# First tokens stored from ScalarE's queue, third piece taken later, experts' weights loaded and split at attention's beginning

### Which function is being tuned?

```python
h = patchify(x) @ W.T + b                        # 128 x 16 x 64
h = concatenate([h, txt], axis=1)                # 128 x 93 x 64
h = h + window_attention(layernorm(h))           # 8 heads of 8, windows of 64
h = h + experts(layernorm(h))                    # 8 experts, 64 -> 256 -> 64, top 2 of a gate
h = h + time_mix(layernorm(h))                   # RWKV-like mixing over the 93 positions
h = h + mlps(layernorm(h))                       # a shared MLP and top 2 of 4 experts
```

### What was edited?

The first two pieces are stored by ScalarE's own queue, right after it has copied them. The third piece's bias, turn and copy, and the flipped time weights, go into attention's step -3, and its store follows the load of the rest of the weights in the SyncE queue; that load no longer waits for anything and is issued behind the first loads. The second half of images and text is loaded behind the store of the third piece. ScalarE makes the four high parts of `w1` at the ends of steps -3 and -2; VectorE splits the gate's weights and makes the four low parts in step -2, ahead of its first maxima. All of that is gone from attention's last steps and from the passage to the experts.

```diff
--- before.py
+++ after.py
@@ -434,11 +434,12 @@
 
     def load_rest(self, sp):
         k = self.k
-
-        sp.wait_ge(self.s_put[2], self.WAVES[2] * 16)
+        sp.dma_start(k.c32[:, FIRST_COLS:F32_COLS], self.a_f32[:, FIRST_COLS:F32_COLS]).then_inc(self.s_rest, 16)
+
+    def load_second_half(self, sp):
+        k = self.k
         sp.dma_start(self.pixels[:, 1, :, :, :, :], self.a_x[1]).then_inc(self.s_pix[3], 16)
         sp.dma_start(k.H[PATCHES:T, B // 2:B, :], self.a_txt[:, B // 2:B, :]).then_inc(self.s_txt[2], 16)
-        sp.dma_start(k.c32[:, FIRST_COLS:F32_COLS], self.a_f32[:, FIRST_COLS:F32_COLS]).then_inc(self.s_rest, 16)
 
     def turn_time(self, pe, out):
         pe.wait_ge(self.s_first, 16)
@@ -812,6 +813,13 @@
         def steps(i, p, meanwhile=None):
             q = 1 - p
             columns(i + 3, q)
+            if isinstance(i, int) and i == -3:
+                em.turn(pe, 2, bank[O])
+                em.turn_time(pe, bank[TA])
+            if isinstance(i, int) and i == -2:
+
+                pe.wait_ge(em.s_tok, em.EARLY)
+                pe.wait_ge(em.s_first_copies, 2)
             turn_inverses(i, p)
             project(i - 1, q)
             queries_keys(i + 3, q)
@@ -834,13 +842,10 @@
             em.multiply(pe, 1, bank[S[1]])
             em.turn(pe, 1, bank[TB_])
             em.multiply(pe, 2, bank[S[2]])
-            em.turn(pe, 2, bank[O])
-            em.turn_time(pe, bank[XV])
-
-            pe.wait_ge(em.s_tok, em.EARLY)
+
+            pe.wait_ge(em.s_tok, 2)
             pe.wait_ge(em.s_halves, 16)
             pe.wait_ge(em.s_spl, em.FIRST_SPLITS)
-            pe.wait_ge(em.s_first_copies, 2)
             pe.wait_ge(s_set, SETS)
 
         return head, steps, project
@@ -932,30 +937,35 @@
         def steps(i, p):
             q = 1 - p
             n.high_by_scalar(act, i + 3, q)
+            if isinstance(i, int) and i == -3:
+                em.bias(act, 2, bank[S[2]])
             place_keys(i + 2, p)
             place_values(i + 1, q)
             copy_probs(i, p, 1)
             copy_probs(i, p, 0)
             columns(i + 3, q)
+            if isinstance(i, int) and i == -3:
+                em.copy(act, 2, bank[O])
+                act.wait_ge(em.s_first_products, 2)
+                nc.scalar.activation(k.time[:, :], bank[TA][0:T, 0:T], ACT.Copy).then_inc(em.s_first_copies, 1)
             copy_inverses(i)
             exps(i + 1, q, 2)
             exps(i + 1, q, 1)
             exps(i + 1, q, 0)
             copy_probs(i, p, 2)
             place_queries(i + 3, q)
-            if isinstance(i, int) and NG - 6 <= i < NG - 2:
-                em.large_weights(act, (i - NG + 6) * em.PART)
+            if isinstance(i, int) and -3 <= i < -1:
+                for part in range(2):
+                    em.large_weights(act, (2 * (i + 3) + part) * em.PART)
 
         def head():
             em.bias(act, 0, bank[S[0]])
             em.copy(act, 0, bank[TA])
+            em.put(act, 0)
             em.scale_projection(act)
             em.bias(act, 1, bank[S[1]])
             em.copy(act, 1, bank[TB_])
-            em.bias(act, 2, bank[S[2]])
-            em.copy(act, 2, bank[O])
-            act.wait_ge(em.s_first_products, 2)
-            nc.scalar.activation(k.time[:, :], bank[XV][0:T, 0:T], ACT.Copy).then_inc(em.s_first_copies, 1)
+            em.put(act, 1)
 
             act.wait_ge(em.s_spl, em.FIRST_SPLITS)
             act.wait_ge(s_set, SETS)
@@ -1105,11 +1115,11 @@
             sums(i + 1, q, 1)
             sums(i + 1, q, 0)
             other_pads(i + 1, q)
+            if isinstance(i, int) and i == -2:
+                em.gate_weights(dve)
+                for part in range(4):
+                    em.low_of_large(dve, part * em.PART)
             maxima(i + 2, p, 1)
-            if isinstance(i, int) and i == NG - 5:
-                em.gate_weights(dve)
-            if isinstance(i, int) and NG - 4 <= i < NG - 2:
-                em.low_of_large(dve, (i - NG + 4) * em.PART)
 
         def second_half():
             em.arrived(dve, NG // 2)
@@ -2175,9 +2185,9 @@
         @block.sync
         def _(sp):
             em.load(sp)
-            for piece in range(em.EARLY):
-                em.put(sp, piece)
             em.load_rest(sp)
+            em.put(sp, 2)
+            em.load_second_half(sp)
             for piece in range(em.EARLY, len(em.PIECES)):
                 em.put(sp, piece)
             spread = e_sync(sp)
@@ -2335,10 +2345,8 @@
             pipeline(dve, a, -6, 2, NG - 6, NG - 3, pause_at=ARRIVED, pause=second_half)
             a(NG - 2, 0, lambda: e_choose(0, *range(12)))
             a(NG - 1, 1)
-            em.low_of_large(dve, 2 * em.PART)
             e_moments(2, 0)
             a_normalise(NG - 1, 1)
-            em.low_of_large(dve, 3 * em.PART)
             e_choose(1, *range(6))
             e(0, 0, lambda: a_add(NG - 1, 1))
             em.mix_weights(dve)
```

### What did one profiled run look like?

The page is one execution under the profiler, slowest core; times in us unless marked ns, Lnnn a source line. Parts: engine busy times, 40 slices in busy tenths (PEclk is TensorE's granted clock), DMA queues, the critical chain, the costliest instruction groups (busy, mean ns, idle before and its releaser), DMA issues.

```text
span 975.5 us, 39262 instructions
## 1 busy us (share of the span) xinstructions
PE 930.5 (95%) x12180; PEld 727.9 (75%) x12180; DVE 827.4 (85%) x3295; ACT 769.2 (79%) x1944; POOL 500.8 (51%) x1009
## 2 busy tenths in 40 slices
PE   5699999999989999999999999989999999999996
PEld 3367666666669999999999998878888566666664
DVE  2798999999968888888888878779999888888884
ACT  1688999999868788788887887869997777777773
POOL 2776778878732323323323333258886445444541
PEclk9699999999989999999999999979999999999997
DMA  6800000000012222222232222300000000000000
GB/s 218 282 7 10 3 2 1 0 0 0 2 33 66 66 77 81 63 63 64 69 84 69 63 63 66 83 16 1 0 0 2 7 18 16 14 13 16 16 15 18
DMA packets 18224, 41.21 MB, mean 42 GB/s; under 512 B 5217, under 2 KB 8961, under 8 KB 17614
## 3 DMA queue, kind: packets, MB, share of 16 engines
q1 hardware_dynamic: 18152, 40.31, 14.2%
HBM read 36.34 MB, written 3.43 MB: 41 GB/s over the span
## 4 chain that ended last, share of the span: by engine, by line
PE 59%; ACT 4%; DVE 4%; issue 4%; POOL 1%; DVEq 1%; ACTq 0%; POOLq 0%
PE bank L1424 16%; PE bank L1404 16%; PE bank L1938 5%; PE bank L1917 3%; PE bank L1692 3%; PE bank L1667 3%; PE bank L1948 2%; PE bank L1704 2%; PE bank L1983 2%; ACT m_wt L1337 2%; PE bank L1188 2%; PE bank L1439 1%; ACT m_h L2023 1%; ACT m_h L2032 1%; PE bank L1680 1%
## 5 line engine op out<-in xcount | busy, mean ns | idle before, releaser
L1487 ACT ACTIVATE e_hidden<-bank,consts 128x372 f32<-128x372 f32 x512 | 264.0, 567 | 70.3 <-PE bank L1404 68.4
L1424 PE MATMUL bank<-e_hidden,consts 128*64 128x186 f32 x2048 | 210.7, 321 | 0.1
L1404 PE MATMUL bank<-x_columns,w_hi 128*64 128x372 f16 x1024 | 170.7, 322 | 0.0
L1404 PE MATMUL bank<-x_columns,w_lo 128*64 128x372 f16 x1024 | 170.2, 321 | 0.0
L1424 PEld LDWEIGHTS bank<-e_hidden,consts 128*64 128x64 f32 x2048 | 156.5, 136 | 6.6 <-issue 0.7
L359 POOL TENSOR_TENSOR norm_parts<-normed,norm_parts 93x256 f16<-93x256 f32 x128 | 85.8, 671 | 138.2 <-DVE norm_parts L341 115.2
L271 POOL TENSOR_TENSOR var_eps<-variances,eps 93x4 f32<-93x4 f32 x96 | 37.5, 391 | 195.8 <-DVE variances L259 185.5
L1537 DVE SCALAR_TENSOR_TENSOR e_weighed<-bank,consts,e_weights 128x186 f32<-128x186 f32 x192 | 70.0, 406 | 40.1 <-PE bank L1424 36.2
L275 POOL TENSOR_TENSOR rstd<-var_eps,neghalf 93x4 f32<-93x4 f32 x96 | 99.4, 1035 | 7.5
L978 POOL TENSOR_TENSOR a_kmask<-a_k,consts 128x752 f32<-128x752 f32 x64 | 91.6, 1452 | 16.6 <-issue 6.6
L233 DVE BATCH_NORM_STATS2 stats<-residual 93x6 f32 (+1 forms) x512 | 83.9, 208 | 10.1 <-DMA residual<-tokens 9.7
(11 more groups left out here) (227 smaller groups left out, 2581.7 us busy)
## 6 DMA issues: line engine op xcount, KB each, us to landing
e_weights<-weights_by_expert SPq DMA_DIRECT2D x128, 186.0 KB, 3.6
pixels<-in_x SPq DMA_DIRECT2D x1, 3072.0 KB, 12.2
out<-residual SPq DMA_DIRECT2D x32, 93.0 KB
consts<-in_f SPq DMA_DIRECT2D x1, 2418.5 KB, 25.1
pixels<-in_x SPq DMA_DIRECT2D x2, 768.0 KB, 5.4
pixels<-in_x SPq DMA_DIRECT2D x1, 1536.0 KB, 9.7
residual<-in_txt SPq DMA_DIRECT2D x1, 1232.0 KB
residual<-in_txt SPq DMA_DIRECT2D x1, 1078.0 KB
```

Of the source, the lines that this page charges most:

```text
L1404: last = nc.tensor.matmul(bank[HB[c % AHEAD]][s * D:(s + 1) * D, 0:N], w[:, c * 128 + s * D:c * 128 + (s + 1) * D], xt[:, p, 0:N], start=m ...
L1424: last = nc.tensor.matmul(of_pair(YB[j % 2])[s * D:(s + 1) * D, e, :], w2[:, c, :], hid[:, c % RING, s * HALF:(s + 1) * HALF], start=c % 2 ...
L1487: nc.scalar.activation(hid[:, c % RING, :], bank[HB[c % AHEAD]][:, 0:N], ACT.Gelu, bias=b1[:, c:c + 1], scale=1.0 / WS0).then_inc(s_g, 1)
```

### What were the times without the change?

| what | value |
|---|---|
| measured time, median of 3 | 972.37 us (971.79 to 973.93) |
| the profiled execution's own time | 977.27 us |
| span of the profile | 975.5 us, granted clock 0.976 |
| PE busy | 930.5 us (95%) |
| VectorE busy | 827.4 us (85%) |
| ScalarE busy | 769.2 us (79%) |
| GpSimd busy | 500.8 us (51%) |
| PE busy in the first four of 40 slices | 5, 6, 9, 9 tenths |
| granted clock in the first four slices | 9, 6, 9, 9 tenths |
| ScalarE's high part of 512 columns (L553), four of them | 0.63 us each (median) |

### Faster or slower?

Change in run time: +1.1%.

The changed kernel takes 985.39 us (median of six runs, 982.24 to 985.66) against 973.27 us (median of six, too). The ratio, which leaves out one run of the kernel before that took 5082.98 us, is 1.0109, 95% interval 1.0094 to 1.0124, so it is about 10.6 us slower. Up to the experts the two traces differ by 10.5 us, which is what the ratio says, and that is where the change acts.

A forecast was written before the change was run, and what follows sets the result against it. It took attention's start and end to be bound by VectorE or by what starts it. 2.6 us saved at the end less 0.3 us lost at the start gave 2.3 us, so 970.1 us, range 966.5 to 974.0 us.

The forecast's parts named there:

- The tokens would land near 14 us: Attention's start: the first store, issued from ScalarE's queue, lands near 14 us, so group 0 is some 5 us earlier.
- the term for the start: Attention's start: the earlier tokens' gain is nearly used up; it ends 1 us early to 2 us late, say 0.3 late.
- The weights' load would cost ScalarE a wait: End of step -3: ScalarE's high parts wait for the 2.4 MB of weights; group 1's high part comes at about 28.3 us.
- The landing "near 27 us": Attention's start: the remaining weights start near 16.5 us, take about 10 us at 230 to 270 GB/s.
- The splits would cost next to nothing at the start: Attention's start: two more 0.63 us high parts, then VectorE's splits, precede the maxima; all within the start's 0.3 us late.
- Attention's end would give back 2.6 us: Attention's end: VectorE runs without a gap; removing four low parts saves 1.95 us, the gate's split some 0.6 us.
- The other side: Attention's start: weights land at 29 us or later, VectorE's 3.3 us of splits wholly behind; about 974.5 us; slower: chance 0.22.

### Why was the prediction wrong?

The main cause of the measured 10.6 us is the early load of 2.4 MB of weights, worth 7.3 us of it. It was queued at 5.17 us, ahead of the first tokens' store at 11.39 us, and the tokens, on which everything in attention waits, landed 6.8 us later (first statistics at 26.04 us instead of 19.28 us). With the stores, the third piece and the place of the splits alike, the place of that load alone moved the kernel from 973.5 us to 981.8 us (ratios to the kernel before of 0.9996 and 1.0071). In the full change, letting the load wait until the first two pieces had landed took it from 985.4 us to 976.3 us. The rest is the splits of the weights into high and low parts at attention's start: with them back at the end the changed kernel took 981.8 us, a net 3.7 us less (1.0109 against 1.0071). The other queue and the later third piece changed nothing clear of noise (0.9996, 0.9983 to 1.0010).

Point by point:

- **The tokens would land near 14 us, since they leave SyncE's queue.** This step failed, and with it the term for the start: it was put at 0.3 us late in all, and the first maxima came 13.3 us late, the later ones 11.9 us. The prediction took the wait of the old kernel for a wait in a queue, and the runs show that another queue does not end it. With the stores moved to ScalarE's queue and the weights loaded last, the first statistics started at 20.09 us against 19.28 us: nothing gained. A store's semaphore counts 16 parts. In the old kernel 5 of those of the first store had landed by 13.5 us and the other 11 only from 17.7 to 19.2 us, when the text's load, issued ahead of them, was through (its last packet ended at 17.9 us); with ScalarE's queue the same 5 landed by 13.8 us and the 11 from 18.4 to 20.0 us. The "DMA: Bandwidth & Descriptors" page of the Trainium skill, section "Queues, rings and completion order", says that SyncE and ScalarE own one ring each on the same 16 DMA engines, and that an engine drains a whole packet of descriptors from one ring before it turns to the next. The traces agree that the engines are shared: with the weights queued early the first packet of ScalarE's queue started at 17.55 us, 6.2 us after its store was issued, and with the weights loaded last at 12.66 us, 1.5 us after. Where an engine turned from one ring to the other no trace here shows.
- **The weights' load would cost ScalarE a wait, and nothing else.** The prediction asked what the load would be late for and not what it would make late. With it no part of the first store landed before 20.3 us, where five had landed by 13.5 us. The wait that was forecast did not come: the weights landed at 29.2 us, and ScalarE reached its first high part at 35.96 us. Even with the load held back until the tokens were in, the weights landed at 27.8 us, 1 us before ScalarE wanted them. The landing "near 27 us" came 2.2 us later than forecast, but nothing waited for it (the rate of 230 to 270 GB/s was read from slices that hold 196 to 311).
- **The splits would cost next to nothing at the start.** They cost 4.4 us there: attention lost 5.1 us from its first statistics on, against 0.7 us with all of them at the end. 1.3 us are ScalarE's high parts, which put off everything behind them (with those alone at the start attention lost 2.0 us). 3.1 us are VectorE's low parts. One of the four took 3.97 us where the others took 0.68 us, while GpSimd was at a row of its instructions (norm_parts and two maskings of keys, 43.01 to 46.47 us). It was not their order: put behind the first maxima, these started 5.5 us earlier, but the gate's 0.17 us split stood for 3.39 us until GpSimd was done, and the kernel took 985.7 us. In the old kernel the same stop fell on a tiny instruction (variances), after the maxima (34.23 us) and the statistics that were ready had been done:

```profile
34.24 0.67 POOL L359 TENSOR_TENSOR norm_parts<-normed,norm_parts 93x256 f16<-93x256 f32 x1
...
34.83 0.59 DVE L233 BATCH_NORM_STATS2 stats<-residual 93x6 f32<-93x64 f32 x4
34.87 2.84 POOL L978 TENSOR_TENSOR a_kmask<-a_k,consts 128x752 f32<-128x752 f32 x2
...
35.34 2.38 DVE L259 SCALAR_TENSOR_TENSOR variances<-means_squares,means_apart_squared 93x4 f32<-93x4 f32 x1
```

The splits pushed that work to the far side of the stop.
- The "SBUF — State Buffer" page of the Trainium skill, section "Who interferes with whom", says that a VectorE instruction with two SBUF inputs contends with a GpSimd instruction that reads SBUF. The low parts, the gate's split and the variances are all of that kind, and the traces agree for GpSimd's row: those that met it stood until it ended, while maxima, which read a bank, took 0.69 us beside norm_parts in the old kernel. They do not show such a stop beside every GpSimd instruction that reads SBUF: next to its 93 x 4 `rstd` (41.33 to 42.53 us) the first two low parts kept their 0.68 us.
- **Attention's end would give back 2.6 us.** The direction was right and the size was not. 0.8 us are shown: all four kernels that split on VectorE at the start made up 0.8 us between the 73rd and the last of the 96 maxima, and the three that split on VectorE at the end nothing. In the changed kernel 0.65 us of it had come before the place of the first low part, so they go with the gate's split (0.53 us there before); ScalarE's high parts, moved alone, had gained 0.3 us there and nothing by the last maxima. From the last maxima to the experts' first addition the changed kernel made up another 0.6 us and the other three of its kind 0.4 to 1.5 us, but the three with VectorE's splits in place 0.1 to 1.1 us as well. So what the four low parts gave back, 1.95 us by their share of the chain of waits, does not stand out of this scatter beyond 0.2 us.
- **The other side was put at 974.5 us, for the case that the weights landed at 29 us or later and VectorE's splits came wholly behind that, the first maxima 4.5 us late.** The weights did land at 29.2 us, but no engine waited for them, and the first maxima came 13.3 us late. That case had the second cause in part and missed the first, so the range ended 11 us below the time.

The sum as it was, from one trace of each kernel: 6.8 us for the late tokens, 5.1 us for the splits and the later third piece, 1.4 us back, 10.5 us where the experts begin, against 10.6 us by the ratio. With the first two pieces stored from SyncE's queue behind the weights the two disagree by 2 us (14.1 and 12.0 us), so the close agreement here is in part luck.

The prediction had no term for TensorE's clock. In the changed kernel TensorE was idle from 17.5 to 32.7 us, and its granted clock was at the lower level (0.50, 1.2 GHz) from 21.4 to 45.2 us and again from 48.7 to 55.5 us; in the old kernel from 23.3 to 37.0 and from 40.3 to 43.7 us. The first, longer stretch cost little: with all splits at the end it was as long (20.4 to 44.2 us), and attention lost 0.7 us from its first statistics on. The second stretch was 6.8 us long in all four kernels with VectorE's splits at the start, and their lag grew by 0.7 to 1.7 us between the 4th and the 25th maxima; it was 3.4 us long in the three others, whose lag did not grow there. So some 0.7 us of VectorE's 3.1 us go with the lower clock behind the stop; no run parts the two.

### What carries over to other kernels?

A second queue hardly takes a small transfer past a large one that has been issued ahead of it, when both run on the same DMA engines (it landed 14.6 us after its issue here, 18.0 us from the same queue, and 7.4 to 8.8 us with the large one issued later): what counts is the bytes in flight on the engines that it needs. So before a load is moved earlier, look at what else is to land in that window, and let it wait for the transfer that starts the pipeline (one wait was worth 8.0 us here). Work moved into the idle time of a pipeline's start is free only if it ends before the ready work behind it and meets no stop. Look at what GpSimd runs at that moment when VectorE's instruction reads two SBUF operands.

### What did the runs show of the hardware?

- A store of 32 KB, issued at 11.4 us from ScalarE's queue behind the first loads and 2.4 MB of weights on SyncE's, landed after 14.6 us; from SyncE's own queue, behind the same load, after 18.0 us; with that load issued later it took 7.4 to 8.8 us (8.1 us in the kernel before, from SyncE's). So the other queue saved 3.4 us of the delay, and not all of it.
- The 77 rows of text (14,336 bytes each) took 0.55 us each (median) before and 1.01 us while the weights were in flight; the last ended at 17.9 and 19.95 us. In the three kernels without the early load the median was 0.55 to 0.71 us, in the five with it 0.96 to 1.02 us: the early load slowed transfers that were ahead of it in its own queue.
- VectorE's instruction of 128 x 8 elements took 3.39 us beside GpSimd's three instructions and 0.17 us clear of them. GpSimd's two maskings took 1.44 us each beside it, no longer than beside the low parts in the changed kernel or beside the old kernel's variances: GpSimd was not slowed.
